# Attention in periods ahead of a mixture of experts: maxima by pairs of heads and in two halves, the split of q and k at the head of a period, the fills behind the scatter

## The edit

The units of the plain scores change their order: from all heads of the first 128 targets, then all of the second, to pair of heads by pair, both halves of the targets in turn. The maxima of heads 0 to 7 are then complete after 8 units and go through split, transpose, copy and DMA in the middle of the period, those of heads 8 to 15 at its end; the transposed scores wait for each half on a semaphore of its own. On ScalarE the second part of the split of q and k moves from behind unit 6 to the head of the period, and VectorE's remainder between the two to behind unit 2 of the maxima (before: unit 5). On GpSimd the last part of the split stands behind three of the eight scatters (before: behind all), two more scatters come ahead of the row scale, and the fills stand ahead of the weights (before: behind them).

```diff
@@ -134,8 +134,8 @@
         mrows = sb("mrows", [2 * MASK_ROWS, B * T], bf16)
         mx = sb("mx", [P, 2, HEADS])
         mres = sb("mres", [P, 2, HEADS])
-        mparts = sb("mparts", [P, 2, PARTS, HEADS], bf16)
-        mt = sb("mt", [PARTS * HEADS, T], bf16)
+        mparts = sb("mparts", [P, 2, 2, PARTS, HH], bf16)
+        mt = sb("mt", [PARTS * HH, 2, T], bf16)
         PT = sb("PT", [P, QUAD, 2, 2, T])
         avs = sb("avs", [P, 2, T])
         rden = sb("rden", [P, 2, HEADS])
...
@@ -451,23 +452,25 @@
                 if b >= 2:
                     take_index(b - 2)
                     scatter(b - 2, 0, 3)
+                if b + AHEAD - 1 < B:
+                    last_part(b + AHEAD - 1)
+                if b >= 2:
+                    scatter(b - 2, 3, 5)
                 if b:
                     row_scale(b - 1)
                 if b >= 2:
-                    scatter(b - 2, 3, TOP)
+                    scatter(b - 2, 5, TOP)
                     keep_tiles(b - 2)
-                if b + AHEAD - 1 < B:
-                    last_part(b + AHEAD - 1)
                 if b + AHEAD < B:
                     inputs(b + AHEAD)
-                if b >= 2:
-                    weights(b - 2)
                 if b == 0:
                     fill_rows(0, FILL_HALF)
                 elif b == 1:
                     fill_rows(FILL_HALF, E + NBUF + 2 * FILL_ROWS - FILL_HALF)
                 else:
                     fill_rows(b * FILL_ROWS + E + NBUF, FILL_ROWS)
+                if b >= 2:
+                    weights(b - 2)
                 if b:
                     slot_sums(b - 1)
             take_index(B - 2)
@@ -535,15 +538,16 @@
                 nc.scalar.activation(h[:, b % 2, :], x1all[:, b, :], ACT.Identity, bias=nm2[:, :], scale=rs2[:, :])\
                     .then_inc(S["h_ready"], 1)
 
-            def max_rows(b):
-                act.wait_ge(S["mtp_ready"], b + 1)
-                if b:
-                    act.wait_ge(S["max_stacked"], 16 * PARTS * b)
-                nc.scalar.activation(mt[:, :], mtp, ACT.Copy).then_inc(S["mt_ready"], 1)
-                act.wait_ge(S["mt_ready"], b + 1)
+            def max_rows(b, half):
+                turn = 2 * b + half
+                act.wait_ge(S["mtp_ready"], turn + 1)
+                if b:
+                    act.wait_ge(max_in[half], 16 * PARTS * b)
+                nc.scalar.activation(mt[:, half, :], mtp, ACT.Copy).then_inc(S["mt_ready"], 1)
+                act.wait_ge(S["mt_ready"], turn + 1)
                 for i in range(PARTS):
-                    row = Qst[ROWS + i:ROWS + i + 1, b % AHEAD, :, :]
-                    act.dma_start(row, mt[i * HEADS:(i + 1) * HEADS, :]).then_inc(S["max_stacked"], 16)
+                    row = Qst[ROWS + i:ROWS + i + 1, b % AHEAD, half * HH:(half + 1) * HH, :]
+                    act.dma_start(row, mt[i * HH:(i + 1) * HH, half, :]).then_inc(max_in[half], 16)
 
             def hidden_t(b):
                 act.wait_ge(S["ht_ready"], b + 1)
@@ -565,25 +569,27 @@
 
                 if b + AHEAD - 1 < B:
                     first_part(b + AHEAD - 1)
+                    second_part(b + AHEAD - 1)
                 for n in range(UNITS_S):
                     probs(b, n)
                     if n == 5 and b:
                         hidden(b - 1)
-                    if n == 6 and b + AHEAD - 1 < B:
-                        second_part(b + AHEAD - 1)
                     if n == 7 and b:
                         hidden_t(b - 1)
                     if n == 9 and b:
                         router_exp(b - 1)
+                    if n == 11 and b + 1 < B:
+                        max_rows(b + 1, 0)
                 if b + 1 < B:
-                    max_rows(b + 1)
+                    max_rows(b + 1, 1)
                 act.wait_ge(S["av_quad"], QUADS * (b + 1))
                 nc.scalar.activation(avs[:, :, :], pav[:, :].rearrange("p (a t) -> p a t", a=2), ACT.Copy).then_inc(S["av_copied"], 1)
 
             for b in range(AHEAD - 1):
                 first_part(b)
                 second_part(b)
-            max_rows(0)
+            max_rows(0, 0)
+            max_rows(0, 1)
             for b in range(B):
                 period(b)
             hidden(B - 1)
@@ -720,19 +726,22 @@
             def maxima(b, first, last):
                 for n in range(first, last):
                     dve.wait_ge(S["s_ready"], UNITS_S * b + n + 1)
-                    tt, u = n // HH, n % HH
+                    tt, u = n % 2, n // 2
                     v.tensor_reduce(mx[:, tt, 2 * u:2 * u + 2], ps[:, n % 2, :].rearrange("p (h s) -> p h s", h=2),
                                     AX.X, ALU.max).then_inc(S["s_used"], 1)
 
-            def split_max(b):
-
-                dve.wait_ge(S["s_used"], UNITS_S * (b + 1))
-                if b:
-                    dve.wait_ge(S["mtp_ready"], b)
-                step(v.tensor_copy(mparts[:, :, 0, :], mx[:, :, :]))
-                step(v.tensor_tensor(mres[:, :, :], mx[:, :, :], mparts[:, :, 0, :], ALU.subtract))
-                step(v.tensor_copy(mparts[:, :, 1, :], mres[:, :, :]))
-                v.tensor_tensor(mparts[:, :, 2, :], mres[:, :, :], mparts[:, :, 1, :], ALU.subtract).then_inc(S["mparts_ready"], 1)
+            def split_max(b, half):
+
+                turn = 2 * b + half
+                dve.wait_ge(S["s_used"], UNITS_S * b + HEADS // 2 * (half + 1))
+                if b:
+                    dve.wait_ge(S["mtp_ready"], turn - 1)
+                part = mx[:, :, half * HH:(half + 1) * HH]
+                step(v.tensor_copy(mparts[:, half, :, 0, :], part))
+                step(v.tensor_tensor(mres[:, :, 0:HH], part, mparts[:, half, :, 0, :], ALU.subtract))
+                step(v.tensor_copy(mparts[:, half, :, 1, :], mres[:, :, 0:HH]))
+                v.tensor_tensor(mparts[:, half, :, 2, :], mres[:, :, 0:HH], mparts[:, half, :, 1, :], ALU.subtract).then_inc(S["mparts_ready"], 1)
+                dve.wait_ge(S["mparts_ready"], turn + 1)
 
             def choose_scores(b):
 
@@ -816,15 +825,17 @@
                 if new:
                     add_biases(b + AHEAD - 1)
                 if nxt:
-                    maxima(b + 1, 2, 4)
+                    maxima(b + 1, 2, 3)
+                if new:
+                    first_rest(b + AHEAD - 1)
+                if nxt:
+                    maxima(b + 1, 3, 4)
                 if prev:
                     residual(b - 1)
                 if nxt:
-                    maxima(b + 1, 4, 6)
-                if new:
-                    first_rest(b + AHEAD - 1)
-                if nxt:
-                    maxima(b + 1, 6, 10)
+                    maxima(b + 1, 4, 8)
+                    split_max(b + 1, 0)
+                    maxima(b + 1, 8, 10)
                 if prev:
                     choose_scores(b - 1)
                 if nxt:
@@ -845,7 +856,7 @@
                     choose_experts(b - 1)
                 if nxt:
                     maxima(b + 1, 14, 16)
-                    split_max(b + 1)
+                    split_max(b + 1, 1)
                 if prev:
                     count(b - 1)
                     keep_experts(b - 1)
...
@@ -961,24 +973,27 @@
                     pe.wait_ge(S["stacked"], STACK * (b + 1))
                 if n >= 2 or b:
                     pe.wait_ge(S["s_used"], UNITS_S * b + n - 1)
-                tt, u = n // HH, n % HH
+                tt, u = n % 2, n // 2
                 for a in range(2):
                     last = mm(ps[:, n % 2, a * T:(a + 1) * T], Qst[0:ROWS, b % AHEAD, 2 * u + a, tt * P:(tt + 1) * P],
                               Kst[0:ROWS, b % AHEAD, 2 * u + a, :], start=True, stop=True)
                 last.then_inc(S["s_ready"], 1)
 
-            def transpose_max(b):
-                pe.wait_ge(S["mparts_ready"], b + 1)
+            def transpose_max(b, half):
+                turn = 2 * b + half
+                pe.wait_ge(S["mparts_ready"], turn + 1)
                 pe.wait_ge(S["v_ready"], min(b + AHEAD - 1, B))
+                if turn:
+                    pe.wait_ge(S["mt_ready"], turn)
                 for tt in range(2):
-                    last = mm(mtp[:, tt * P:(tt + 1) * P], mparts[:, tt, :, :].rearrange("p i h -> p (i h)"), idb[:, :],
+                    last = mm(mtp[:, tt * P:(tt + 1) * P], mparts[:, half, tt, :, :].rearrange("p i h -> p (i h)"), idb[:, :],
                               start=True, stop=True)
                 last.then_inc(S["mtp_ready"], 1)
 
             def scores_t(b, n):
 
-                if n == 0:
-                    pe.wait_ge(S["max_stacked"], 16 * PARTS * (b + 1))
+                if n % HH == 0:
+                    pe.wait_ge(max_in[n // HH], 16 * PARTS * (b + 1))
                 if n >= 2 or b:
                     pe.wait_ge(S["probs_ready"], UNITS_S * b + n - 1)
                 hp, s = n // 2, n % 2
@@ -1058,17 +1073,21 @@
                         hidden_t(b - 1)
```

(8 more changed lines are left out.)

## The program it belongs to

```python
    def _L0_xattn_ref(target, source, target_mask, source_mask, Wq, bq, Wk, bk, Wv, bv):
        ...
        dot = jnp.einsum('bhdt,bhds->bhts', q, k) / math.sqrt(HEAD_DIM)
        mask = target_mask[:, :, :, None] * source_mask[:, :, None, :]
        dot = mask * dot - (1.0 - mask) * NEG
        amap = jax.nn.softmax(dot, axis=-1) * mask
        out = jnp.einsum('bhts,bhds->bhdt', amap, v)
        return out.reshape(b, HEADS * HEAD_DIM, t)
    ...
            scores = jax.nn.sigmoid(logits)
            ...
            topk_idx = jax.lax.top_k(tmp_scores, TOP_K)[1]
            topk_w = jnp.take_along_axis(scores, topk_idx, axis=1)
            topk_w = topk_w / (topk_w.sum(-1, keepdims=True) + 1e-20)
    ...
    x = x + jnp.tanh(g_xattn[0]) * _L0_xattn_ref(_layernorm(x, axis=-1), ctx_2048, mask_Bx1x2048_fk1, mask_Bx1x2048_fk1, ...)
    x = x + jnp.tanh(g_ffn[0]) * _L0_ffn_ref(_layernorm(x, axis=-1), ...)
    return x
```

## Baseline

| What | Value |
|---|---|
| Median of 3 runs | 691.0 us |
| The profiled execution: its time | 693.1 us |
| The profiled execution: its span | 690.8 us |
| TensorE matmul busy | 484.0 us (70%) |
| VectorE busy | 311.2 us (45%) |
| ScalarE busy | 168.6 us (24%) |
| GpSimd busy | 334.6 us (48%) |
| Mean granted TensorE clock of the span | 0.833 |
| Maxima (L724) | 128 of 686 ns, at 49.1 to 287.5 us |
| Sets of a maximum's parts (L732) | 8, at 60.1 to 288.2 us |

### One profiled run, no edit

The page is one execution under the profiler, slowest core; times in us unless marked ns, Lnnn a source line. Parts: engine busy times, 40 slices in busy tenths (PEclk is TensorE's granted clock), DMA queues, the critical chain, the costliest instruction groups (busy, mean ns, idle before and its releaser), DMA issues.

```text
span 690.8 us, 9862 instructions
## 1 busy us (share of the span) xinstructions
PE 484.0 (70%) x2378; PEld 286.4 (41%) x2378; DVE 311.2 (45%) x896; ACT 168.6 (24%) x380; POOL 334.6 (48%) x513
## 2 busy tenths in 40 slices
PE   1316848778776488784988888888878777778640
PEld 1202334435343234332465555555555445555420
DVE  2826645776667466634522333333333333333224
ACT  0100523343324234242121212222212212121110
POOL 5420405584848386687770000003175858838554
PEclk9999955765667566555998999999999999999985
DMA  6344987753443412112064888888998999989872
GB/s 210 60 86 80 183 307 236 248 125 112 96 124 93 119 57 105 70 62 99 23 214 124 244 256 261 255 249 269 290 273 264 295 274 272 282 262 281 276 227 76
DMA packets 74537, 128.47 MB, mean 186 GB/s; under 512 B 10568, under 2 KB 43848, under 8 KB 73232
## 3 DMA queue, kind: packets, MB, share of 16 engines
q1 hardware_dynamic: 62272, 92.84, 48.2%
q0 software_dynamic: 11184, 34.88, 14.4%
q10 hardware_dynamic: 1056, 0.46, 0.2%
HBM read 86.49 MB, written 41.45 MB: 185 GB/s over the span
## 4 chain that ended last, share of the span: by engine, by line
DMA 37%; SPq 18%; PE 14%; POOL 14%; issue 10%; DVE 5%; ACT 1%; ACTq 0%; POOLq 0%; DVEq 0%
DMA XR<-tok_rows 17%; DMA tok_rows<-zeros 6%; DMA YG<-mrows_d 5%; POOL tok_rows L439 5%; PE pt L1146 4%; SPq L319 4%; SPq L318 4%; DMA parts_d<-parts 3%; SPq L331 3%; SPq L326 2%; SPq L338 2%; PE pav L1001 2%; PE pj L1124 2%; PE pt L987 2%; DMA tok_rows<-h,idx 2%
## 5 line engine op out<-in xcount | busy, mean ns | idle before, releaser
L1131 PE MATMUL ps<-W,XT 128*128 128x352 f32 x356 | 123.1, 469 | 0.3 <-ACT XT L595 0.3
L724 DVE TENSOR_REDUCE mx<-ps 128x2 f32<-128x512 f32 x128 | 84.9, 686 | 51.5 <-PE ps L966 48.9
L561 ACT ACTIVATE PT<-pt 128x512 f32<-128x512 f32 x128 | 74.3, 596 | 103.9 <-PE pt L987 103.3
L966 PE MATMUL ps<-YG 76*128 76x256 bf16 x256 | 69.7, 376 | 40.2 <-DVE mx L724 23.8
L1146 PE MATMUL pt<-W,INTT 88*128 88x256 f32 x352 | 93.0, 387 | 0.0
L906 DVE COPY YR<-pt 128x256 f32<-128x256 f32 x88 | 37.3, 424 | 118.5 <-PE pt L1146 118.5
L507 POOL TENSOR_TENSOR poolpad<-powc 128x1 f32<-128x1 f32 x32 | 5.9, 198 | 163.0 <-DMA tok_rows<-YR 162.9
L987 PE MATMUL pt<-YG 79*128 79x256 bf16 x256 | 68.7, 373 | 21.8 <-DMA YG<-mt 12.3
L1124 PE MATMUL pj<-cs,XR 128*128 128x128 f32 x180 | 39.3, 301 | 59.5 <-DMA XR<-tok_rows 59.0
L439 POOL DMA_INDIRECT tok_rows<-h,idx x64 | 64.2, 1002 | 18.6 <-issue 16.1
L896 DVE TENSOR_TENSOR INT<-SIL,ps 128x176 f32<-128x176 f32 x89 | 30.0, 337 | 95.3 <-ACT SIL L600 95.3
(11 more groups left out here) (171 smaller groups left out, 564.3 us busy)
## 6 DMA issues: line engine op xcount, KB each, us to landing
W<-wexp_dram SPq DMA_DIRECT2D x92, 352.0 KB, 3.4
W<-wdown_dram SPq DMA_DIRECT2D x92, 192.0 KB, 3.9
tok_rows<-zeros POOLq DMA_DIRECT2D x33, 512.0 KB, 9.0
XR<-tok_rows SPq DMA_DIRECT2D x92, 128.0 KB, 3.6
tok_rows<-YR SPq DMA_DIRECT2D x88, 128.0 KB, 3.4
YG<-parts_d SPq DMA_DIRECT2D x72, 64.0 KB
YG<-parts_d SPq DMA_DIRECT2D x24, 192.0 KB
parts_d<-parts SPq DMA_DIRECT2D x8, 384.0 KB, 2.7
```

Of the source, the lines that this page charges most:

```text
L561: nc.scalar.activation(PT[:, hp % QUAD, s, :, :], pt[:, n % 2, :].rearrange("p (h t) -> p h t", h=2), ACT.Exp).then_inc(S["probs_ready"], 1)
L724: v.tensor_reduce(mx[:, tt, 2 * u:2 * u + 2], ps[:, n % 2, :].rearrange("p (h s) -> p h s", h=2), AX.X, ALU.max).then_inc(S["s_used"], 1)
L966: last = mm(ps[:, n % 2, a * T:(a + 1) * T], Qst[0:ROWS, b % AHEAD, 2 * u + a, tt * P:(tt + 1) * P], Kst[0:ROWS, b % AHEAD, 2 * u + a, :], ...
L1131: last = mm(ps[:, n % 2, 0:2 * I], XT[:, n % 2, k, :], W[:, n % NBUF, k * 2 * I:(k + 1) * 2 * I], start=(k == 0), stop=(k == KF - 1))
```

## On the chip

The kernel now needs 1.4% less time.

The changed kernel takes 683.15 us (median of 20 runs) against 690.94 us (20 runs); the ratio is 0.9864 with a 95% interval of 0.9834 to 0.9895. That is 9.4 us less (7.3 to 11.5), where 23 us less were forecast.

The account below looks back on a forecast made before the run. The prediction took GpSimd's chain, with the landing of the zeros, to set the attention periods, and TensorE's lower clock to limit the gain. Its terms, -15 - 7 - 3 + 2 = -23 us, made 691 into 668 us, range 654 to 684.

Parts of the forecast that it names:

- The bound: Attention stage: the slots' periods follow GpSimd, 35.4 us from first scatter to first scatter, with weights and landing of zeros on the chain.
- the earlier fills: GpSimd, attention stage: fills ahead of the weights start 6.7 us earlier, counted as about 5 us in three periods, 15 us.
- 7 us for the maxima: Attention stage: maxima in halves remove TensorE's 13.8 us wait for their rows; partly in the same periods, so 7 us.
- The costs: Attention stage: eight more small splits, transposes and sets of three DMAs add some 2 us, partly hidden by DVE and queues.
- The earlier split: First periods of the attention stage: splitting q and k earlier was estimated to save 3 us.
- The clock: TensorE, last periods: busy 33.30 of 40 us at clock 0.50, so shut gaps can return as a lower clock; no size.
- The rival: Attention periods set by TensorE-VectorE ping-pong at lower clock, earlier fills sharing DMA engines: 688 us; chance of within 2% 0.26.

## Looking back

### Why the prediction missed: two waits side by side, and a part given back

**The bound.** The forecast said that GpSimd's chain from scatter to scatter, held by the landing of the zeros, set the middle periods. It was one of two such holds. In the same periods TensorE waited for the rows of maxima. Before the change, periods 3 to 5 (three of the eight, one for each sample) held 26.4 us of the first wait and 12.9 us of the second. With the fills moved ahead of the weights and nothing else, the wait for the zeros fell from 29.0 to 4.8 us over the stage, the chain went through the landing of the rows of maxima in each of the three periods (8.12, 7.25 and 9.21 us), they took 105.42 in place of 105.22 us, and the kernel took 0.9974 of the time before (0.9926 to 1.0021): nothing. With the maxima in halves and nothing else, the wait for their rows was gone, 22.4 us of wait for the zeros stayed, periods 3 and 4 took 36 us, period 5 fell from 35.76 to 27.56 us, and the kernel took 0.9938 (0.9886 to 0.999), 4.3 us less. With the whole change, the three periods fell from 105.22 to 93.95 us.

**The step that failed** is the count of the earlier fills at their full worth, "I count about 5 us of it in each of three periods, 15 us", to which 7 us for the maxima were added. Both waits were real and both went, but they lay side by side, and the sum counted each in full. 22 us for the two became 11.3 us. The term of 15 us was the worst: the earlier fills gave nothing that can be seen by themselves, and the changed kernel with its fills put back behind the weights took 683.67 us (0.9873 of the time before) against 683.15 us (0.9864). Why they can be spared on top of the rest is argued and not shown: the last part of the split, the scatters and the row scale kept their new places in that kernel, and only 10.6 us of wait for the zeros came back.

**The main cause of the measured outcome**: the two waits together gave no more than 11.3 us in periods 3 to 5 because each held the same periods and because the next bound stood at 31 to 32 us, less than 4 us below the 35 us of before; of that lead 3.2 us went again in the last two periods and 1.3 us behind them. In periods 3 and 4 the next bound is TensorE, VectorE and ScalarE in turns, through scores, maxima and router: the changed kernel's chain has no scatter and no landing on it there. From period 5 on the chain goes through a loop of scatters, row scale, hidden rows, router and slots. The number that shows the first half is the 0.9974 of the fills alone; the second half is shown by periods 6 and 7, 52.88 us before, 56.10 us after, and 52.85 us with GpSimd's order of before put back in the last three periods.

**The costs** were put at 2 us for the extra splits, transposes and DMAs. What the forecast left out was the place of the moved work on GpSimd: the row scale behind five scatters and no longer three, and the fills directly ahead of the weights, whose large multiply then meets VectorE's first router step (1.38 us in place of 0.2 to 0.3). With GpSimd's order of before put back in the last three periods alone, these took 82.32 in place of 86.80 us. The meeting of the two steps accounts for that in one of the three periods only, 1.1 us.

**The earlier split**, 3 us in the first periods: not borne out by the trace. Period 2 ended at 157.09 us before and at 157.49 us after, at 157.94 to 158.86 us in three further kernels that are the same up to there, and at 158.70 us with the halves and no earlier split. The split was not run alone, so what it gives by itself stays open.

**The clock.** The forecast feared that shut gaps would come back as a lower clock. In periods 3 to 5, where the gaps were shut, the granted clock went from 0.60, 0.70 and 0.60 to 0.73, 0.71 and 0.56; in periods 6 and 7 from 0.55 and 0.50 to 0.56 and 0.50. TensorE's speed is on the path of the late periods: the same instructions took 77.58 us (27.56 + 27.50 + 22.52) at the clocks 0.69, 0.74 and 0.65 in the kernel with the halves alone, against 82.32 us at 0.56, 0.56 and 0.50. Why one execution was granted more than the other is open, and it need not be the kernel: period 2 took 33.10 us at 0.64 and 30.86 us at 0.78 in two executions with the same instructions up to there. The Trainium skill, page "TensorE: Matmul & The Clock Gate", Part 1, says that activity releases the throttle, so that shut gaps should raise the clock. By that rule, the trace agrees in period 3 (0.60 to 0.73), shows next to nothing in period 4 (0.70 to 0.71), and goes the other way in period 5, which was shortened from 35.76 to 30.70 us while the clock fell from 0.60 to 0.56; there the measurement decides.

**The late periods**, in one table of what they took in all (periods 5 to 7):

| | GpSimd in the changed order | GpSimd in the order of before |
|---|---|---|
| all matmuls | 86.80 us | 82.32 us |
| half of the matmuls of probabilities and values | 85.31 us | 77.77 us |

Leaving out half of these matmuls gives 1.5 us with the new order and 4.6 us with the old one, each from one execution. It is the same pattern as in the middle periods, two paths of nearly one length, each hiding what the other gives up.

**The rival** that was named for the other side had the periods set by TensorE and VectorE in turns at the lower clock, so that hardly anything is left (688 us). Its path was right for periods 3 and 4, where the changed kernel's chain is these two engines with ScalarE, though at a granted clock of 0.73 and 0.71 and 3.1 us below the length before. Both the forecast's 668 and the rival's 688 us are off the 683 us.

### What to carry to other kernels

A wait's total in a profile says how long an engine stood, not what its removal brings. Before two such totals are added, see whether they fall in the same periods: if they do, one alone may be worth nothing (here 24 us of wait gone and no time won) and the two together are worth the distance to the next bound. The chain of a run with one of them taken out names the other (here the landings of the rows of maxima). When work is moved ahead of other work on an engine off the path, look at what now stands behind it and at what it now runs beside: two scatters ahead of a row scale, and fills and a multiply beside a router step, cost here what the last two periods lost, 3.2 us.

### What the runs showed of the hardware that was not expected

A VectorE step of 128x64 elements that takes 0.20 us took 1.38 us when it began together with a GpSimd multiply of 128x512, and a two-input one of 0.23 us took 1.19 us; the multiply kept its 1.26 to 1.28 us. The step need not begin behind the multiply to lose: in period 4 of the kernel with GpSimd's late order put back, it began 0.84 us ahead of it, while GpSimd was issuing the two fills, took 2.18 us and ended 0.07 us behind the multiply. Whether the issue of the fills holds it up or the multiply alone is not told apart.

The granted clock of TensorE differed in stretches with the same instructions: in the late periods 0.69, 0.74 and 0.65 against 0.56, 0.56 and 0.50 in two kernels, and in period 2 0.64 against 0.78 in two executions with the same instructions up to there.
